# A shorter reciprocal root, constant products in two waits, and a new table for the opening of an attention kernel

### Which function is being tuned?

```python
def _L0_conv_ref(x, qk_w, qk_b, v_w, v_b, proj_w, proj_b, temperature):
    v = conv1x1(x, v_w, v_b).reshape(B, nh, hd, H * W)
    x_ = x.reshape(B, C, Hd, DOWN, Wd, DOWN).mean(axis=(3, 5))
    qk = conv1x1(x_, qk_w, qk_b).reshape(B, 2, nh, hd, Hd * Wd)
    q, k = (qk[:, 0], qk[:, 1])
    q = q / jnp.maximum(jnp.linalg.norm(q, axis=-1, keepdims=True), EPS)
    k = k / jnp.maximum(jnp.linalg.norm(k, axis=-1, keepdims=True), EPS)
    attn = jnp.einsum('bhdn,bhen->bhde', q, k) * temperature[None]
    attn = jax.nn.softmax(attn, axis=-1)
    out = jnp.einsum('bhde,bhen->bhdn', attn, v).reshape(B, C, H, W)
    return conv1x1(out, proj_w, proj_b)

x = x + _L0_conv_ref(_gn(x), ...)          # _gn: 32 groups, eps 1e-5
```

### What does the change do?

The reciprocal root on one column is written with `tensor_scalar`, whose scalars are columns, in two dependent instructions per Newton step instead of three; its factor is carried as a constant. `scale_scores` has one instruction less. In the opening TensorE multiplies the averaging matrix by the identity, fourteen times ahead of the first T block and twelve times ahead of the turned scores, into banks that are not read. The table `first` moves some pieces to other slots.

```diff
-    first = Plan(slots=19, pools={0: 8, 2: 9, 6: 10, 7: 11, 9: 12, 10: 13, 11: 14, 13: 15}, shift=3,
-                  squares={2: 8, 6: 9, 7: 10, 8: 11, 10: 12, 11: 13, 14: 14, 15: 15},
-                  turns={5: 8, 7: 9, 8: 10, 9: 11, 11: 12, 12: 13, 15: 14, 16: 15},
-                  grams={7: 8, 8: 9, 9: 10, 10: 11, 13: 12, 15: 13, 17: 14, 18: 15},
-                  stats={}, group=0, split_gram=0, t={1: 0, 2: 1, 5: 2}, norms={1: 0, 2: 1, 5: 2},
-                  scores={3: 0, 6: 1, 7: 2}, logits=8, softmax=13, proj=14,
+    first = Plan(slots=19, pools={0: 8, 4: 9, 6: 10, 7: 11, 9: 12, 10: 13, 11: 14, 13: 15}, shift=3,
+                  squares={2: 8, 7: 9, 9: 10, 11: 11, 12: 12, 14: 13, 15: 14, 16: 15},
+                  turns={4: 8, 7: 9, 8: 10, 9: 11, 11: 12, 12: 13, 15: 14, 16: 15},
+                  grams={7: 8, 8: 9, 9: 10, 10: 11, 14: 12, 16: 13, 17: 14, 18: 15},
+                  stats={}, group=0, split_gram=0, t={1: 0, 2: 1, 4: 2}, norms={1: 0, 2: 1, 4: 2},
+                  scores={3: 0, 4: 1, 7: 2}, logits=8, softmax=12, proj=14,
                   value=16, splits={14: 0, 15: 1})
...
+            def keep_busy(bank, n):
+
+                for _ in range(n):
+                    nc.tensor.matmul(bank[:, 0:P], group_avg[:, :], ident[:, :], start=True, stop=True)
...
             for u in range(first.slots):
                 intake(u, first, taken_early, 0)
+                if first.t.get(u) == 0:
+                    pe.wait_ge(w_hi_ready, NT)
+                    keep_busy(main_bank[1], 14)
+                if u == first.logits:
+                    pe.wait_ge(s_read, NT)
+                    keep_busy(main_bank[0], 12)
...
+            def rsqrt_column(y, v):
+
+                a = newton_a[:, 0:1]
+                link(nc.vector.tensor_scalar(a.bitcast(I32), v.bitcast(I32), 1, None, ALU.logical_shift_right))
+                link(nc.vector.tensor_scalar(y.bitcast(I32), a.bitcast(I32), -1.0, RSQRT_MAGIC, ALU.mult, ALU.add))
+                factor = 1.0
+                for _ in range(3):
+                    link(nc.vector.tensor_scalar(a, y, v, y, ALU.mult, ALU.mult))
+                    link(nc.vector.tensor_scalar(y, a, -3.0 * factor ** 2, y, ALU.add, ALU.mult))
+                    factor = -2.0 * factor ** 3
+                return 1.0 / factor
...
                 link(nc.vector.tensor_copy(gmv, bank_c[:, 0:2]))
-                link(nc.vector.tensor_tensor(mean2, gmv[:, 0:1], gmv[:, 0:1], ALU.mult))
-                link(nc.vector.scalar_tensor_tensor(out=var, in0=gmv[:, 1:2], scalar=GN_EPS, in1=mean2,
-                                                    op0=ALU.add, op1=ALU.subtract))
-                rsqrt(rstd, var)
...
+                link(nc.vector.tensor_scalar(mean2, gmv[:, 0:1], gmv[:, 0:1], None, ALU.mult))
+                link(nc.vector.tensor_scalar(var, gmv[:, 1:2], GN_EPS, mean2, ALU.add, ALU.subtract))
+                scale = rsqrt_column(root, var)
...
+                link(nc.vector.tensor_scalar(rstd, root, scale, None, ALU.mult))
+                nc.vector.tensor_scalar(delta, gmv[:, 0:1], rstd, None, ALU.mult).then_inc(mean_ready, 1)
```

More of the change, by code:

```diff
@@ L146, in conv_attention_program @@
         all_squares, all_sums, mean2, var = [newton_a[:, 2 + n:3 + n] for n in range(4)]
-        gmv = newton_a[:, 2:4]
+        gmv, root = newton_a[:, 2:4], newton_a[:, 1:2]
         w_sums = cols(12)
         eff_bias = cols(6)
-        n_eff_bias = cols(6)
         norm_b = cols(6)
@@ L973, in group_scale @@
                 link(nc.vector.tensor_copy(gmv, bank_c[:, 0:2]))
-                link(nc.vector.tensor_tensor(mean2, gmv[:, 0:1], gmv[:, 0:1], ALU.mult))
-                link(nc.vector.scalar_tensor_tensor(out=var, in0=gmv[:, 1:2], scalar=GN_EPS, in1=mean2,
-                                                    op0=ALU.add, op1=ALU.subtract))
-                rsqrt(rstd, var)
[L978 to L982, removed]
+                link(nc.vector.tensor_scalar(mean2, gmv[:, 0:1], gmv[:, 0:1], None, ALU.mult))
+                link(nc.vector.tensor_scalar(var, gmv[:, 1:2], GN_EPS, mean2, ALU.add, ALU.subtract))
+                scale = rsqrt_column(root, var)
+                nc.vector.tensor_scalar(rstd_g, root, scale / POOL ** 4, None, ALU.mult)
+                nc.vector.tensor_scalar(half_rstd, root, 0.5 * scale / POOL ** 4, None, ALU.mult)
+                nc.vector.tensor_scalar(negmean[:, s.parity:s.parity + 1], neg_shift[:, s.parity:s.parity + 1],
+                                        gmv[:, 0:1], None, ALU.subtract)
+                link(nc.vector.tensor_scalar(rstd, root, scale, None, ALU.mult))
+                nc.vector.tensor_scalar(delta, gmv[:, 0:1], rstd, None, ALU.mult).then_inc(mean_ready, 1)
             def gram_low(s):
@@ L1029, in scale_scores @@
                 link(nc.vector.tensor_tensor(eff_bias, kq_bias_flat, w_delta, ALU.subtract))
-                link(nc.vector.tensor_scalar(n_eff_bias, eff_bias, float(NPOS), None, ALU.mult))
-                link(nc.vector.scalar_tensor_tensor(out=norm_b, in0=w_s, scalar=2.0, in1=n_eff_bias,
+                link(nc.vector.scalar_tensor_tensor(out=norm_b, in0=eff_bias, scalar=0.5 * NPOS, in1=w_s,
                                                     op0=ALU.mult, op1=ALU.add))
-                link(nc.vector.tensor_tensor(norm_b, norm_b, eff_bias, ALU.mult))
+                link(nc.vector.scalar_tensor_tensor(out=norm_b, in0=norm_b, scalar=2.0, in1=eff_bias,
+                                                    op0=ALU.mult, op1=ALU.mult))
                 link(nc.vector.tensor_tensor(norm_b, norm_b, norm2, ALU.add))
@@ L1039, in scale_scores @@
                 link(nc.vector.tensor_tensor(key_cols[:, NT:2 * NT], rnorm[:, 0:NT], w_s[:, 0:NT], ALU.mult))
-                nc.vector.tensor_tensor(sum_q, w_s[:, NT:2 * NT], n_eff_bias[:, NT:2 * NT], ALU.add)
+                nc.vector.scalar_tensor_tensor(out=sum_q, in0=eff_bias[:, NT:2 * NT], scalar=float(NPOS),
+                                               in1=w_s[:, NT:2 * NT], op0=ALU.mult, op1=ALU.add)
                 nc.vector.tensor_tensor(rq_temp, rnorm[:, NT:2 * NT], temp, ALU.mult)
```

### Where does the old version spend its time?

How to read it: one execution, slowest core, us unless ns; L and a number is a source line. 1 busy time by engine, 2 the same in 40 slices (tenths; PEclk the granted TensorE clock), 3 DMA queues, 4 the chain that set the end, 5 groups by cost and what they waited for, 6 DMA issues and landing times.

```text
span 1344.3 us, 21155 instructions
## 1 busy us (share of the span) xinstructions
PE 1309.8 (97%) x7275; PEld 1138.6 (85%) x7275; DVE 978.6 (73%) x2994; ACT 873.9 (65%) x1385; POOL 12.7 (1%) x24
## 2 busy tenths in 40 slices
PE   5789999999999999999999999999999999999999
PEld 4678888888888888888888888888888888888887
DVE  7887878776877767878676877767878776875632
ACT  6555775757667576775757667576775757666454
POOL 1100000000000000000000000000000000000000
PEclk9879999999999999999999999999999999999999
DMA  9324553544545444553544545444553544542223
GB/s 341 92 84 142 172 168 132 164 165 141 180 149 166 148 143 157 172 171 129 163 166 142 180 149 175 133 150 154 173 171 128 164 164 141 181 149 95 79 102 126
DMA packets 109721, 205.06 MB, mean 153 GB/s; under 512 B 10032, under 2 KB 11184, under 8 KB 109616
## 3 DMA queue, kind: packets, MB, share of 16 engines
q1 hardware_dynamic: 109616, 203.73, 46.6%
HBM read 103.03 MB, written 100.66 MB: 152 GB/s over the span
## 4 chain that ended last, share of the span: by engine, by line
PE 94%; DVE 4%; ACT 1%; issue 1%; DMA 0%; DVEq 0%; ACTq 0%
PE main L415 20%; PE main L417 19%; PE main L416 19%; PE bank_f L544 3%; PE bank_f L468 3%; PE gram_a L482 2%; PE bank_c L415 2%; PE bank_c L417 2%; PE bank_d L415 2%; PE bank_d L417 2%; PE bank_d L416 2%; PE bank_c L416 2%; PE bank_d L544 2%; PE gram_b L490 1%; PE gram_b L416 1%; PE gram_b L417 1%
## 5 line engine op out<-in xcount | busy, mean ns | idle before, releaser
L695 ACT ACTIVATE staged<-main,small 128x512 f32<-128x512 f32 x384 | 263.2, 687 | 370.9 <-PE main L417 351.4
L415 PE MATMUL main<-x_hi,m_hi 128*128 128x512 f32 x1152 | 470.5, 408 | 1.2 <-DVE m_lo L1099 1.2
L417 PE MATMUL main<-x_hi,m_lo 128*128 128x512 f32 x1152 | 451.1, 392 | 0.0
L416 PE MATMUL main<-x_lo,m_hi 128*128 128x512 f32 x1152 | 450.4, 391 | 0.0
L884 DVE SCALAR_TENSOR_TENSOR x_lo<-xs,small,x_hi 128x1536 fp32r<-128x1536 f32 x128 | 232.6, 1817 | 166.1 <-ACT x_hi L686 164.8
L417 PEld LDWEIGHTS main<-x_hi,m_lo 128*128 128x128 f32 x1152 | 216.2, 188 | 47.9
L415 PEld LDWEIGHTS main<-x_hi,m_hi 128*128 128x128 f32 x1152 | 217.1, 188 | 40.0 <-DVE m_lo L1099 1.4
L416 PEld LDWEIGHTS main<-x_lo,m_hi 128*128 128x128 f32 x1152 | 217.4, 189 | 38.3
L707 ACT ACTIVATE squares<-xs,small 128x1536 bf16<-128x1536 f32 x128 | 200.8, 1569 | 0.0
L686 ACT ACTIVATE x_hi<-xs,small 128x1536 fp32r<-128x1536 f32 x128 | 200.8, 1569 | 0.0
L903 DVE SCALAR_TENSOR_TENSOR halves<-xs,small 128x768 f32<-128x768 f32 x112 | 113.3, 1012 | 11.0 <-DMA xs<-x 10.6
(11 more groups left out here) (211 smaller groups left out, 2052.5 us busy)
## 6 DMA issues: line engine op xcount, KB each, us to landing
xs<-x SPq DMA_DIRECT2D x128, 768.0 KB, 5.4
y<-staged SPq DMA_DIRECT2D x384, 256.0 KB, 3.1
xs<-L_conv_qk_w SPq DMA_DIRECT2D x1, 1152.0 KB, 14.1
xs<-L_conv_v_w SPq DMA_DIRECT2D x1, 576.0 KB, 14.9
xs<-L_conv_proj_w SPq DMA_DIRECT2D x1, 576.0 KB, 10.8
small<-L_conv_temperature SPq DMA_DIRECT2D x4, 0.4 KB, 9.5
small<-L_conv_qk_b SPq DMA_DIRECT2D x2, 1.5 KB, 7.6
small<-L_conv_v_b SPq DMA_DIRECT2D x1, 1.5 KB, 5.7
```

The costliest lines, as they stand in the source:

```text
L415: nc.tensor.matmul(dst, lhs[0], rhs[0], start=start, stop=False, skip_group_check=skip)
L416: nc.tensor.matmul(dst, lhs[0], rhs[1], start=False, stop=False, skip_group_check=skip)
L417: return nc.tensor.matmul(dst, lhs[1], rhs[0], start=False, stop=stop, skip_group_check=skip)
L695: nc.scalar.activation(staged[:, u % STAGES, :], main_bank[u % 3][:, :], ACT.Identity, bias=bias[:, NT * s.parity + o:NT * s.parity + o + ...
```

### How long did it take before?

| what | value |
| --- | --- |
| time, median of 3 runs | 1346.32 us (1345.2 to 1347.02) |
| profiled execution: its time, its span | 1346.73 us, 1344.3 us |
| TensorE busy, share of the span | 97% |
| VectorE, ScalarE busy | 73%, 65% |
| first product of a unit starts | 90.81 us |
| granted TensorE clock, 34 to 40 us | 0.50 |
| granted TensorE clock, 52 to 54 us | 0.50 |
| granted TensorE clock, 70 to 80 us | 0.50 |
| granted TensorE clock, 85 to 200 us | 1.00 |

### What was expected?

TensorE runs without idle time from its first main product at 90.8 us, so only the opening counts. A lead of 5 to 6 us by the third score block, part given back, leaves about 4 us: 1342.4 us, range 1339.6 to 1344.8.

### What happened to the run time?

Run time stayed within half a per cent, down by 0.3%.

| | before | after |
| --- | --- | --- |
| time, median of 9 runs each | 1347.09 us | 1342.21 us |
| ratio, 95% interval | | 0.997 (0.9961 to 0.9978) |
| span of the profiled execution | 1344.3 us | 1340.2 us |
| first product of a unit starts | 90.81 us | 86.51 us |
| from there to the end of the span | 1253.5 us | 1253.7 us |

The account below looks back on a forecast made before the run.

Parts of the forecast that it names:

- lead of about 4 us at the end of the opening: From the logits on, ScalarE's order is unchanged, so a lead of about 4 us remains, giving 1342.4 us.
- About 2 us from the root: Opening, ahead of T block 0: eight dependent steps instead of eleven, avoiding slow forms, take about 2 us less.
- The fourteen products fill 3.1 to 3.7 us, end in time and keep the clock up: Ahead of the first T block: they end before the data; the clock stays up, so its products take about 2 us less.
- The moved pooling removes most of the 2.33 us wait: Opening's scores: the second pooling, moved behind the first two score readings, removes most of TensorE's 2.33 us wait.
- The lead at the third score block: By the third score block in the opening, a lead of 5 to 6 us was expected.
- The twelve products give 1.5 to 2 us back: Ahead of the turned scores: against a 1.37 us wait they last about 2.7 us, ending 1.5 to 2 us after their data.
- The wait during the logits and the low clock behind it stay: At the logits, TensorE's 3.51 us wait and the low clock stay; should that clock vanish, another 2 us go.
- The root in the later images lies off the path: In the later images, behind the opening, the shorter root was not expected to change the time.

### Why was the prediction right, and where it was not?

The prediction was 1342.4 us with a lead of about 4 us at the end of the opening; the kernel took 1342.21 us and the lead was 4.30 us. That the time fits to 0.2 us is in part luck: it was reckoned from 1346.32 us, the median of three runs, and nine runs put the kernel before at 1347.09 us, so the gain was forecast as 3.9 us and measured as 4.9 us (4.1 us between the two profiled spans).

The main cause of the outcome is the stretch ahead of T block 0, the first products of the Gram matrix with the key and query weights. VectorE's group scale became 1.9 us shorter because its steps no longer wait for GpSimd, and the wait of TensorE that is left, filled with constant products, no longer lets the clock fall, which saves another 2.0 us at T block 0 and the transposes behind it. With the old group scale and root put back alone the kernel took 1345.98 us, 3.8 of the 4.9 us; with the fourteen products taken out alone 1343.98 us. The parts taken one at a time add up to more than 4.9 us, in part because the short root and the fourteen products keep up the clock of the same stretch.

- **About 2 us from the root: the size came out, in part by luck, and the reason was half wrong.** The prediction reckoned with the stretch from the root's first step to the scaling of the mean, 3.7 us, and there with fewer steps, eight instead of eleven at 0.2 us, and with forms that avoid the slow ones. That stretch became only 0.99 us shorter (3.69 to 2.70 us). The other 0.94 us come from the two steps ahead of the root, the square of the mean and the variance (1.44 to 0.50 us), which the prediction left out. The step that failed is the price of a new step: the next one starts 0.25 or 0.31 us behind it, so that the six inner ones take 1.67 us, hardly less than nine old ones without GpSimd, 1.75 us. The gain is the slow steps. Four old steps took 0.65 to 0.72 us while GpSimd split weights from 28.3 to 32.4 us; with GpSimd held back they took 0.16 us each, and the old eleven-step stretch took 3.18 us, less than the new one's 3.39 us (both from the copy of the statistics to the last step). The Trainium skill's page "SBUF — State Buffer" (section "SBUF: two separate sides") says that a VectorE instruction with two SBUF inputs and a GpSimd instruction that reads SBUF exclude each other through a shared port pair; the two traces agree, 0.65 us beside GpSimd and 0.16 us without it. The fewer steps pay for the dearer forms: with eleven steps in the new forms the kernel took 1348.22 us, 0.44 us of it lost in the opening and 5.06 us in the later images.
- **The fourteen products fill 3.1 to 3.7 us, end in time and keep the clock up: right.** They took 3.39 us, 0.50 us were left, and the clock over T block 0 was 1.00 instead of 0.50. They began 0.59 us later than they could, as they wait for ScalarE's reading of their bank.
- **The moved pooling removes most of the 2.33 us wait: right.** 0.97 us are left, and with the old table put back alone the kernel took 1343.85 us, 1.6 us more. The lead at the third score block, forecast at 5 to 6 us, was 4.95 us, a hair below. The scaling of the scores, which has one instruction less and which the prediction put at nothing, became 0.18 us shorter on VectorE (3.85 to 3.67 us); no run takes that back alone.
- **The twelve products give 1.5 to 2 us back: mis-sized.** Its own numbers, 2.7 us of products less a wait of 1.37 us, give 1.3 us, and they end at 57.66 us, 1.4 us after the scaled scores. But VectorE, which needs the turned scores next, is busy with a pooling until 58.4 us and idles only 0.73 us. That is the term on the path: VectorE's lead over the kernel before goes from 5.13 us at that pooling to 4.32 us at the logits. The prediction compared TensorE with its own data and not with what its consumer was doing. The kernel without them took 1341.79 us, a difference that the intervals leave open.
- **The wait during the logits and the low clock behind it stay: right.** 3.97 us instead of 3.51, and the clock was at 0.50 from 64 to 76 us, as it was from 68 to 80 us before.
- **The root in the later images lies off the path: it cost nothing, but it is neither shorter nor far from the path.** From the first unit product to the end the kernel takes 1253.7 us, before 1253.5 us. In a later image GpSimd does nothing; from the copy of the statistics to the last step the new form takes 3.39 us and the old one took 3.18. With a root whose nine inner steps are 0.57 us longer in all, the same part took 1258.75 us. TensorE, busy without a gap in the page, lost 0.39 us in each of thirteen later images.

### What carries over to other kernels?

Before steps are taken out of a chain of small VectorE instructions, look at the duration of each: here the steps that ran beside GpSimd took four times as long as the same steps without it, and forms that do not wait brought the gain. Those forms had a price of their own, 0.25 to 0.31 us a step instead of 0.19, which fewer steps had to pay for: with eleven of them the kernel was slower than before. A wait of TensorE on the path has a second price in the clock of the work behind it, and constant products that fill it cost nothing here where they ended before the data came (0.50 us before), and at most 0.73 us where they ended 1.4 us after it, as the engine that needed the result was busy for part of that. A page on which an engine is busy for all of a stretch does not show how much room the other engines have left; a small lengthening off the path shows it.

### What did the runs show of the hardware?

One execution may keep the clock through a wait in which another loses it. The wait of 1.61 us ahead of the third score block stands in the changed kernel's trace and in that of the kernel without the twelve products, which differ only in what comes later; the stretch behind it, in the first and in the second:

```profile
50.00:52.00 2.00, 1.62 (x15) 1.38 (x14) 1.97 (x13) 0.42 (x2) 0.00 (x0) 1.00 0.04 8
```

```profile
50.00:52.00 2.00, 2.00 (x11) 2.00 (x11) 1.48 (x8) 0.28 (x1) 0.00 (x0) 0.50 0.03 8
```

The second ran score block 2 in 2.81 us instead of 1.50 and took 1343.19 us, where four of its six runs took 1341.0 to 1341.9 us. Nine runs of the changed kernel fall apart in the same way, seven at 1341.8 to 1342.4 us and two at 1344.0. That the same event parts those is likely, but not shown, as no trace of the two was taken. The Trainium skill's page "TensorE: Matmul & The Clock Gate" (section "What's actually happening") says that the chip's watch over TensorE's activity runs on its own and does not restart with a kernel, so that the point at which the clock changes differs between executions; the two traces agree, 1.00 and 0.50 in the same stretch of work. Behind the same wait (1.62 to 1.63 us) the clock also fell in the traces with the old root put back and with GpSimd held back (score block 2 in 2.81 and 2.74 us), and held in those without the fourteen products and with eleven steps (1.50 us).

GpSimd holds back more than instructions with two inputs. In the changed kernel the shift of the pooled block (128x384, one tensor and one column) takes 1.30 us beside GpSimd in the opening and 0.42 us in a later image without it, and the scaling of three columns 1.10 and 0.22 us. Single columns with a column as scalar took 0.21 to 0.28 us in both. It also goes the other way: in the changed kernel VectorE's second norm products, which read two tensors in SBUF, start at 41.64 us, 0.02 us ahead of GpSimd's last operation of 128x384; they take their 0.94 us, and that operation takes 1.92 us where the first of its kind took 1.12. With GpSimd held back, its operation started 0.03 us ahead of them, and they took 1.93 us.
